# Two 64-row down projections side by side in the array, and down projections taken by pairs of experts, in an fp32 MoE kernel

## The chip, the cores and the metric

The kernel runs on one core of a Trainium2 chip. The metric is the device time of one execution in microseconds (us). Before the change the median of three runs is 179.05 us (178.6 to 180.64). The engines are TensorE (PE, matmuls; PEld is its weight load), VectorE (DVE), ScalarE (ACT), GpSimd (POOL) and SyncE (SP, which here only issues DMAs).

## The reference, cut to what matters

Two layers over x of shape 4 x 256 x 256 (1024 tokens of 256 channels), all in fp32. Each layer gates x with a bidirectional linear scan over time and feeds the result h to a feed-forward part. In the first layer that part is a shared gated MLP of width 704 and a mixture of eight experts of width 176, two experts per token, each expert with 320 slots. The second layer has a small MLP and needs the first layer's output.

```python
x = x + L0_ffn(wkv(x, k, w0, u0, cond), ...)
x = x + L1_ffn(wkv(x, k, w1, u1, cond), ...)
# in L0_ffn, E, K, I, J = 8, 2, 176, 704:
C = ceil(T * K / E * 1.25)                       # 320 slots
buf = zeros((E, C, d)).at[e_flat, safe_pos].set(x_flat[tok])
gate, up = split(einsum('ecd,edm->ecm', buf, w_up_gate), [I])
out_buf = einsum('eci,eid->ecd', silu(gate) * up, w_down)
y = zeros((T, d)).at[tok].add(w * out_buf[e_flat, safe_pos])
```

## The kernel before, in words

Everything runs on one core, each engine with an instruction list written out by hand, and semaphores between them. The work has three stages.

First, until about 80 us, the scans of layer 0, the router, and three quarters of the shared MLP. Tokens are scattered into `slots_in` in device memory by POOL's indirect DMAs.

Second, the experts. SP loads a pair of experts' slots (640 rows) into `buf` in two DMAs, a head of two tiles and a rest of three (`load_pair`, L286). PE transposes them in three steps per pair (`slots_T(t)`, t = 3q, 3q+1, 3q+2 for pair q) into the banks `tp0` and `tp1` alternately, ACT copies them to `bufT` (`take_bufT`). `expert_up(e)` makes gate and up in the three banks `hb0` to `hb2`: the intermediate width 176 is cut into 112 (j = 0) and 64 (j = 1). ACT applies silu (`silu`), DVE multiplies (`hidden`) into `hidm`, and each up projection waits with its first matmul for the `hidden` that frees its banks (`chunk_before`). `expert_down(e)` multiplies each of three slot tiles (128, 128 and 64 slots) with two matmuls, the 112-wide part and the 64-wide part; the latter is padded with zeros to 112 rows, so that both have the same shape. The tiles r = 0 and 1 lie in bank `dn0`, r = 2 in `dn1`. ACT copies the banks to `outb` (`take_out(e)`, one copy of 128x512 and one of 64x256) and SP stores them to `slots_out` (`store_expert(e)`, two DMAs, after both copies of that expert).

The order around it: PE does `expert_up(e)`, the transposes due there, then `expert_down(e-1)`. ACT and DVE follow the same order of chunks (a chunk c is one `silu` and one `hidden`; the experts' chunks are 19 to 34). Between the chunks DVE does the scans of layer 1; the table `STEPS1` says how many steps of them stand in front of each chunk, and what is left over (four steps of the last batch row) comes behind chunk 34. SP's list is: load pairs 0 and 1, then per pair q: `load_pair(q + 2)`, `store_expert(2q)`, `store_expert(2q + 1)`.

Third, POOL fetches each token's two expert rows from `slots_out` with 16 indirect DMAs, four per batch row (L403). It waits first for all stores (`written`) and for DVE's last product of layer 1's scans (`q1_ready`). In the meantime PE does the rest of the shared MLP (`shared_up` of chunks 35 to 39, `shared_down(3)`). Then DVE combines (`combine`, L778 and L783), PE transposes (`turn_x1`, L979), and layer 2's MLP runs batch row by batch row to the end.

Of the kernel before, what the change touches and what calls it, by code (L numbers as in the profile page):

```python
# [24 lines left out]
SLOT_TILES = (CAP + P - 1) // P  # L25
EXP30 = 10686474581524.463
# [19 lines left out]
def adaln_ffn(nc, x_cm, x_tm, k_cm, cond, wu, router, sup, sdn, mup, mdn, l1w, out):  # L46
# [3 lines left out]
    with ExitStack() as ctx:  # L50
# [37 lines left out]
        mdn_s = sb("mdn_s", [IA, E, 2, C])  # L88
# [8 lines left out]
        hidm = sb("hidm", [IA, 2, 2, SLOT_TILES * P])  # L97
        outb = sb("outb", [P, 2, 3, C])

        zero = outb[:].rearrange("p k r d -> p (k r d)")[:, 0:512]  # L100
# [34 lines left out]
        tp = [bank(f"tp{i}") for i in range(2)]  # L135

# [82 lines left out]
        mo_ready = sem("mo_ready")  # L219
        mo_taken = sem("mo_taken")  # L220
        written = sems("written", 2)
# [19 lines left out]

        def got_of(b, j, i):
            g = got if b < 2 else got2
            return g[:, j, (b % 2) * TB + i]

        def store_expert(sp, e):
            sp.wait_ge(mo_taken, 2 * (e + 1))
            rows = slots_out[e * CAP:(e + 1) * CAP]
            sp.dma_start(rows[0:2 * P].rearrange("(r p) d -> p r d", p=P), outb[:, e % 2, 0:2]).then_inc(written[e % 2], 16)
            sp.dma_start(rows[2 * P:CAP], outb[0:CAP - 2 * P, e % 2, 2]).then_inc(written[e % 2], 16)  # L250

        @block.sync
        def _(sp):
# [27 lines left out]
            sp.dma_start(mdn_s[:, :, 0], mdn[:, 0:IA].rearrange("e i d -> i e d")).then_inc(ld_mdn, 16)  # L281
            sp.dma_start(mdn_s[0:IB, :, 1], mdn[:, IA:I].rearrange("e i d -> i e d")).then_inc(ld_mdn, 16)
# [26 lines left out]
        def _(pool):  # L309
# [65 lines left out]
            pads = (hid[JR:P, :, JC], sdn_s[JR:P, JC], hidm[IB:IA, :, 1], mdn_s[IB:IA, :, 1], hidm[0:IB, :, 1, CAP:], hidm[:, :, 0, CAP:])  # L375
# [20 lines left out]
            pool.wait_ge(written[0], 32 * (E // 2))  # L396
            pool.wait_ge(written[1], 32 * (E // 2))
# [15 lines left out]
        def _(act):  # L413
# [63 lines left out]
            def silu(c):  # L477
# [4 lines left out]
                kind, _, j = chunks[c]  # L482
# [5 lines left out]
                elif j == 0:  # L488
                    src, dst = bank0[0:IA, 0:CAP], gate_a[0:IA, c % 2]
                else:  # L490
                    src, dst = bank0[P - IB:P, 0:CAP], gate_a[0:IB, c % 2]
                nc.scalar.activation(dst, src, ACT.Silu).then_inc(silu_ready, 1)  # L492

            def take_bufT(t):
# [5 lines left out]
                src = tp[t % 2][:, 0:n * CH * P].rearrange("p (c s) -> p c s", c=CH)  # L500
                nc.scalar.copy(dst, src).then_inc(bufT_ready, 1)

            def take_out(e):
                if e >= 2:
                    act.wait_ge(written[e % 2], 32 * (e // 2))
                act.wait_ge(mo_ready, 2 * e + 1)
                nc.scalar.copy(outb[:, e % 2, 0:2], dn[0][:].rearrange("p (r d) -> p r d", r=2)).then_inc(mo_taken, 1)
                act.wait_ge(mo_ready, 2 * e + 2)
                nc.scalar.copy(outb[0:CAP - 2 * P, e % 2, 2], dn[1][0:CAP - 2 * P, 0:C]).then_inc(mo_taken, 1)
# [13 lines left out]
            for t in range(3):  # L523
                take_bufT(t)
            for e in range(E + 1):
                turned_pair = e % 2 == 0 and e + 2 < E
                t = 3 * (e // 2 + 1)
                if e < E:
                    scales(nearly + 2 * e)
                    silu(nearly + 2 * e)  # L530
                    scales(nearly + 2 * e + 1)
                    silu(nearly + 2 * e + 1)
                if turned_pair:
                    take_bufT(t)
                    take_bufT(t + 1)
                if e % 2 == 1 and e + 1 < E:
                    take_bufT(3 * (e + 1) // 2 + 2)
                if e >= 1:
                    take_out(e - 1)
            scales(nlate)  # L540
            for c in range(nlate, nchunks):
                silu(c)
# [524 lines left out]
```

## Time and profile before

| what | value |
|---|---|
| median of three runs | 179.05 us |
| the profiled execution's time | 179.44 us |
| its span, first to last instruction | 177.7 us |
| busy: PE, DVE, ACT, POOL | 144.6, 134.6, 71.2, 69.2 us |
| mean granted clock of PE | 0.987 of 2.4 GHz |

The share of busy time is an average over stages with different limits. PE is nearly full from 83.8 to 145 us, DVE is nearly full in parts of it. A "pass" below is one MATMUL record: an fp32 matmul leaves two, an fp32 transpose one. Starts are in us from the span's start. The name of a tile tells the bank or buffer; `dn`, `tp`, `hb` and `dk` are banks of PSUM, where `dk` is the fourth of the `hb` list.

### The profile page before, as it was taken

The numbers are of one execution on the slowest core, as the hardware profiler recorded it, in microseconds if no ns is written. First come the engines' busy times: TensorE is split into PE (matmuls) and PEld (weight loads), VectorE is DVE, ScalarE is ACT, GpSimd is POOL, SyncE is SP. The second block draws the span as 40 slices with busy tenths as digits, with TensorE's granted clock in tenths as the row PEclk, the third lists the DMA queues.
The fourth block names the chain that finished last, engine by engine and source line by source line (L and its number), as shares of the span: only waits on it lengthen the run. The fifth ranks groups of instructions, "written<-read, shape, count | busy, mean of one in ns | idle before, by whom it ended". The sixth has DMA issues, their size and how long they took to land.

```text
span 177.7 us, 2207 instructions
## 1 busy us (share of the span) xinstructions
PE 144.6 (81%) x666; PEld 117.6 (66%) x666; DVE 134.6 (76%) x293; ACT 71.2 (40%) x168; POOL 69.2 (39%) x83
## 2 busy tenths in 40 slices
PE   0000297799999969995999999899999977999992
PEld 0000285688898858883777877677788856878781
DVE  0899979999998996724499969967589434787624
ACT  3699374454053005223427534623633201232330
POOL 5388022732487770560050050050002577762130
PEclk9999999789999999999999999999999999999998
DMA  4999999995002320129702072012104033332111
GB/s 96 255 340 369 395 413 258 194 279 200 1 31 96 111 87 32 37 48 331 281 1 74 3 221 74 30 44 76 61 17 148 30 116 90 112 101 89 59 59 59
DMA packets 14843, 23.61 MB, mean 133 GB/s; under 512 B 1974, under 2 KB 10375, under 8 KB 14704
## 3 DMA queue, kind: packets, MB, share of 16 engines
q1 hardware_dynamic: 13296, 19.49, 35.1%
q0 software_dynamic: 1536, 3.99, 7.1%
q8 instruction: 5, 0.08, 0.2%
q14 instruction: 6, 0.05, 0.1%
HBM read 15.29 MB, written 8.39 MB: 133 GB/s over the span
## 4 chain that ended last, share of the span: by engine, by line
PE 40%; DVE 33%; issue 9%; DMA 7%; POOL 7%; ACT 2%; SPq 0%; DVEq 0%; POOLq 0%; ACTq 0%
PE hb L833 23%; PE dn L833 10%; DVE euk L647 9%; POOL ek L403 4%; DVE df L604 4%; DVE nf L604 3%; PE tp L847 3%; DVE euk L639 2%; DMA buf<-slots_in 2%; DMA ekv<-slots_out,get_at 2%; DMA cond_s<-cond 2%; POOL ekv L403 2%; PE tp L923 2%; PE dk L833 2%; DVE df L597 1%
## 5 line engine op out<-in xcount | busy, mean ns | idle before, releaser
L833 PE MATMUL hb<-xc,sup_s 128*128 128x256 f32 x176 | 43.1, 404 | 2.3 <-DVE hid L684 2.3
L833 PEld LDWEIGHTS hb<-xc,sup_s 128*128 128x128 f32 x176 | 35.3, 204 | 8.2 <-DVE hid L684 3.1
L492 ACT ACTIVATE gate_a<-hb 128x256 f32<-128x256 f32 (+3 forms) x40 | 16.1, 403 | 35.5 <-PE hb L833 28.3
L343 POOL TENSOR_TENSOR euv<-euv,nf 128x512 f32<-128x512 f32 x6 | 7.8, 1296 | 55.6 <-DVE nf L604 55.6
L833 PE MATMUL hb<-bufT,mup_s 128*112 128x320 f32 (+1 forms) x96 | 27.3, 434 | 1.0 <-issue 0.5
L647 DVE RECIPROCAL euk<-euk 128x256 f32<-128x256 f32 x16 | 26.8, 1714 | 0.0
L847 PE MATMUL tp<-turn,xc 128*128 128x136 f32 x32 | 5.5, 325 | 22.4 <-DVE xc L656 22.4
L833 PEld LDWEIGHTS hb<-bufT,mup_s 128*112 128x112 f32 (+1 forms) x96 | 17.1, 181 | 9.1 <-issue 1.7
L833 PE MATMUL dn<-mdn_s,hidm 112*128 112x256 f32 x96 | 22.1, 380 | 0.0
L833 PE MATMUL dn<-sdn_s,hid 128*128 128x256 f32 x96 | 21.7, 381 | 0.1
L355 POOL DMA_INDIRECT slots_in<-htok,put_at x16 | 16.3, 1019 | 10.2 <-DVE put_at L729 5.8
L847 PEld LDWEIGHTS tp<-turn,xc 128*128 128x128 f32 x32 | 5.0, 225 | 22.9 <-issue 20.9
L833 PEld LDWEIGHTS dn<-sdn_s,hid 128*128 128x128 f32 x96 | 18.0, 190 | 2.8 <-DVE hid L684 0.5
L833 PEld LDWEIGHTS dn<-mdn_s,hidm 112*128 112x128 f32 x96 | 17.8, 190 | 2.7 <-issue 0.3
L684 DVE TENSOR_TENSOR hidm<-hb,gate_a 112x320 f32<-112x320 f32 (+1 forms) x16 | 7.6, 483 | 11.1 <-ACT gate_a L492 11.0
L684 DVE TENSOR_TENSOR hid<-hb,gate_a 128x256 f32<-128x256 f32 (+1 forms) x24 | 9.5, 412 | 4.6 <-ACT gate_a L492 4.5
L604 DVE TENSOR_TENSOR_SCAN df<-dk,df,gd 128x255 f32<-128x255 f32 x16 | 11.0, 724 | 0.9 <-ACT gd L445 0.9
L604 DVE TENSOR_TENSOR_SCAN nf<-dk,nf,gn 128x255 f32<-128x255 f32 x16 | 11.0, 731 | 0.1
L337 POOL TENSOR_TENSOR euv<-euk,k 128x512 f32<-128x512 f32 x8 | 10.2, 1274 | 0.4 <-DVE euk L613 0.4
L597 DVE TENSOR_TENSOR_SCAN df<-dk,ek 128x256 f32<-128x256 f32 x16 | 10.1, 668 | 0.0
L597 DVE TENSOR_TENSOR_SCAN nf<-dk,ekv 128x256 f32<-128x256 f32 x16 | 10.0, 661 | 0.0
L403 POOL DMA_INDIRECT ek<-slots_out,get_at x8 | 7.7, 956 | 5.6 <-DVE euk L660 3.5
(107 smaller groups left out, 203.1 us busy)
## 6 DMA issues: line engine op xcount, KB each, us to landing
mup_s<-mup SPq DMA_DIRECT2D x4, 704.0 KB, 15.3
slots_in<-outb SPq DMA_DIRECT2D x10, 256.0 KB, 9.2
slots_out<-outb SPq DMA_DIRECT2D x8, 256.0 KB, 2.2
buf<-slots_in SPq DMA_DIRECT2D x4, 384.0 KB, 4.7
k<-k_cm SPq DMA_DIRECT2D x4, 256.0 KB, 3.8
xc<-x_cm SPq DMA_DIRECT2D x4, 256.0 KB, 8.3
sup_s<-sup SPq DMA_DIRECT2D x2, 512.0 KB, 8.7
xt<-x_tm SPq DMA_DIRECT2D x1, 1024.0 KB, 11.0
```

The source lines that it names most:

```text
L337: nc.gpsimd.tensor_tensor(euv[:, n % 2], euk[:, l, b], k[:, b], ALU.mult).then_inc(euv_ready, 1)
L343: nc.gpsimd.tensor_tensor(euv[:, n % 2], euv[:, n % 2], nf[:], ALU.add).then_inc(num_ready[n], 1)
L355: nc.gpsimd.indirect_dma_start(out=slots_in, out_offset=bass.IndirectOffsetOnAxis(ap=put_at[:, j, n:n + 1], axis=0), in_=htok[:, n], in_of ...
L403: nc.gpsimd.indirect_dma_start(out=got_of(b, j, i), out_offset=None, in_=slots_out, in_offset=bass.IndirectOffsetOnAxis(ap=get_at[:, j, b ...
L492: nc.scalar.activation(dst, src, ACT.Silu).then_inc(silu_ready, 1)
L597: nc.vector.tensor_tensor_scan(fwd[:, c], d, src[:, b, c], 0.0, ALU.mult, ALU.add).then_inc(fwd_done, 1)
L604: nc.vector.tensor_tensor_scan(rev(both[:, c, 0:T - 1]), d, rev(gained[:, c, 0:T - 1]), both[:, c, T - 1:T], ALU.mult, ALU.add).then_inc(b ...
L639: after(tick(nc.vector.tensor_tensor(eu, eu, df[:], ALU.add)))
L647: nc.vector.reciprocal(eu[:, c], eu[:, c]).then_inc(den_ready, 1)
L684: nc.vector.tensor_tensor(dst, up, g, ALU.mult).then_inc(hid_ready, 1)
L833: return nc.tensor.matmul(dst, w, m, start=first, stop=last)
L847: last = nc.tensor.matmul(tp[i][:, at:at + P + E], xc[:, b, c, i * P:(i + 1) * P], turn[:, c], start=c == 0, stop=c == CH - 1, skip_group_ ...
```

## The change

The width-64 parts of two experts e = 2q and 2q + 1 now stand in the two halves of one tile: `hidt` and `mdn_t` hold the even expert's 64 rows in partitions 0 to 63 and the odd one's in 64 to 127. The weights of the odd experts' second part are laid out with gate and up exchanged, so that `silu` and `hidden` write there. The zero padding of the 64-wide part is gone. `hidm` holds four experts' 112-wide parts.

The down projection is cut into `down_main(e)` (three matmuls over 112 rows) and `down_ends(q)` (six matmuls over 64 rows for a pair, even and odd expert in turn, each to another bank than its neighbour). The six slot tiles of a pair lie in three banks, `eb = dn0, dn1, tp1`: dn0 the even expert's tiles 0 and 1, tp1 the odd expert's tiles 0 and 1, dn1 both tiles 2. One `take_out(q)` per pair copies the three banks in the order tp1, dn0, dn1, each 128x512. Both experts' stores wait for all three copies. Since tp1 is taken by the down projections, transposes from t = 6 on use tp0 alone. A main part is done two experts behind its up projection instead of one, and the ends of a pair behind the main part of its odd expert; in front of the last two main parts stands one shared up projection (chunk 35).

```diff
-        mdn_s = sb("mdn_s", [IA, E, 2, C])
+        mdn_s = sb("mdn_s", [IA, E, C])
+        mdn_t = sb("mdn_t", [P, E // 2, C])
...
+        eb = dn + tp[1:]
...
+        def turned_in(t):
+
+            return tp[t % 2 if t < 6 else 0]
+
+        def turned_behind(e):
+
+            q = e // 2
+            behind = (3 * q + 2, 3 * q + 3) if e % 2 == 0 else (3 * q + 4,)
+            return [t for t in behind if t < 3 * (E // 2)]
...
         def store_expert(sp, e):
-            sp.wait_ge(mo_taken, 2 * (e + 1))
+            at, rest = ((0, 2), (4, 3))[e % 2]
+            sp.wait_ge(mo_taken, SLOT_TILES * (e // 2 + 1))
...
+            for i in range(2):
+                sp.dma_start(mdn_t[i * IB:(i + 1) * IB], ends[i]).then_inc(ld_mdn, 16)
...
-            pool.wait_ge(written[0], 32 * (E // 2))
-            pool.wait_ge(written[1], 32 * (E // 2))
+            pool.wait_ge(written, 32 * E)
...
+            def take_out(q):
+                if q >= 1:
+                    act.wait_ge(written, 64 * q)
+                for i in OUT_ORDER:
+                    act.wait_ge(mo_ready[i], q + 1)
+                    nc.scalar.copy(outb[:, 2 * i:2 * i + 2], eb[i][:].rearrange("p (r d) -> p r d", r=2)).then_inc(mo_taken, 1)
...
-                    pe.wait_ge(bufT_ready, t - 1)
+                    pe.wait_ge(bufT_ready, t - 1 if t <= 6 else t)
...
+            def down_main(e):
+                q = e // 2
...
+                pe.wait_ge(hid_ready, nearly + 2 * e + 1)
                 for r in range(SLOT_TILES):
...
+                    nc.tensor.matmul(dst, hidm[:, e % 4, r * P:(r + 1) * P], mdn_s[:, e],
+                                     start=half == 0, stop=False, skip_group_check=True)
...
+            def down_ends(q):
+                pe.wait_ge(hid_ready, nearly + 4 * q + 4)
+                down_end(2 * q, 2).then_inc(half_ready, 1)
+                down_end(2 * q + 1, 0)
+                down_end(2 * q, 0)
+                down_end(2 * q + 1, 1).then_inc(mo_ready[2], 1)
+                down_end(2 * q, 1).then_inc(mo_ready[0], 1)
+                pe.wait_ge(half_ready, q + 1)
+                down_end(2 * q + 1, 2).then_inc(mo_ready[1], 1)
+
+            slots_T(0)
+            slots_T(1)
+            for e in range(E):
+                expert_up(e)
+                turns = turned_behind(e)
+                for t in turns[:1]:
                     slots_T(t)
...
+                if e >= 2:
+                    down_main(e - 2)
+                for t in turns[1:]:
+                    slots_T(t)
+                if e >= 2 and e % 2 == 1:
+                    down_ends(e // 2 - 1)
+            shared_up(nlate)
+            down_main(E - 2)
+            down_main(E - 1)
+            down_ends(E // 2 - 1)
```

On PE, from the first transposes of slots to the down projection of expert 1, the kernel before has this order. `hb<-bufT,mup_s` is an up projection (of expert 0, 1 and 2 in turn), `tp<-ident,buf` transposes, `dn<-mdn_s,hidm` a whole down projection.

```order
L923 MATMUL tp<-ident,buf 128x128 x10
L833 MATMUL hb<-bufT,mup_s 112x320 x4
L833 MATMUL hb<-bufT,mup_s 128x320 x2
L923 MATMUL tp<-ident,buf 128x128 x8
L833 MATMUL hb<-bufT,mup_s 112x320 x4
L833 MATMUL hb<-bufT,mup_s 128x320 x2
L923 MATMUL tp<-ident,buf 128x128 x2
L833 MATMUL dn<-mdn_s,hidm 128x256 x6
L833 MATMUL hb<-bufT,mup_s 112x320 x4
L833 MATMUL hb<-bufT,mup_s 128x320 x2
L923 MATMUL tp<-ident,buf 128x128 x8
L833 MATMUL dn<-mdn_s,hidm 128x256 x6
```

The same place after the change, from the up projection of expert 1 to the first ends (`mdn_t,hidt`); main parts are `mdn_s,hidm`.

```order
L849 MATMUL hb<-bufT,mup_s 112x320 x4
L849 MATMUL hb<-bufT,mup_s 128x320 x2
L939 MATMUL tp<-ident,buf 128x128 x4
L849 MATMUL hb<-bufT,mup_s 112x320 x4
L849 MATMUL hb<-bufT,mup_s 128x320 x2
L939 MATMUL tp<-ident,buf 128x128 x2
L971 MATMUL dn<-mdn_s,hidm 128x256 x3
L939 MATMUL tp<-ident,buf 128x128 x4
...
L971 MATMUL tp<-mdn_s,hidm 128x256 x2
L971 MATMUL dn<-mdn_s,hidm 128x256
```

Between the up projections of experts 1 and 2 no down projection stands any more, only transposes; the first main part comes behind the up projection of expert 2, the second behind that of expert 3.

Behind the up projection of expert 7, PE had two whole down projections and then the shared part:

```order
L833 MATMUL dn<-mdn_s,hidm 128x256 x12
L833 MATMUL hb<-xc,sup_s 128x256 x18
L833 MATMUL dn<-sdn_s,hid 128x256 x6
```

Now the main part of expert 5, the ends of pair 2, a shared up projection, the main parts of experts 6 and 7 and the ends of pair 3 stand there (tp and dn alternate with the two halves):

```order
L971 MATMUL tp<-mdn_s,hidm 128x256 x2
L971 MATMUL dn<-mdn_s,hidm 128x256
L976 MATMUL dn<-mdn_t,hidt 128x256
L976 MATMUL tp<-mdn_t,hidt 128x256
...
L849 MATMUL hb<-xc,sup_s 128x256 x4
L971 MATMUL dn<-mdn_s,hidm 128x256 x3
L971 MATMUL tp<-mdn_s,hidm 128x256 x2
L971 MATMUL dn<-mdn_s,hidm 128x256
L976 MATMUL dn<-mdn_t,hidt 128x256
L976 MATMUL tp<-mdn_t,hidt 128x256
...
L849 MATMUL hb<-xc,sup_s 128x256 x14
```

The last stores of both experts hang on the end of this second piece, where they hung on 12 matmuls. On SP's queue the rows are the same in both kernels, load of pair q + 2, then the stores of experts 2q and 2q + 1; what moved is the count of copies that the first store of a pair waits for, from the even expert's own two to the pair's three.

## Rows read from the trace of the kernel before

**Rows 1.** Chain that ended last: start us, us, what.

```profile
87.29 0.87 PE tp L923 x8
...
91.61 2.59 PE dn L833 x12
94.20 3.26 PE hb L833 x12
...
126.23 3.25 PE hb L833 x12
...
129.96 0.07 DVE hidm L684
...
137.64 0.76 DVE euk L660
138.53 0.75 issue
139.28 1.01 POOL ek L403
...
153.37 3.28 DMA ekv<-slots_out,get_at
```

**Rows 2.** Timeline of SP's queue: start us, us, engine, line, operation.

```profile
94.63 0.36 SPq L249 DMA_DIRECT2D slots_out<-outb  x1
...
102.28 0.59 SPq L290 DMA_DIRECT2D buf<-slots_in  x1
...
135.27 0.36 SPq L249 DMA_DIRECT2D slots_out<-outb  x1
135.67 0.48 SPq L250 DMA_DIRECT2D slots_out<-outb  x1
```

**Rows 3.** DMA issues: xcount, KB each, median us to landing.

```profile
slots_out<-outb SPq DMA_DIRECT2D x8, 256.0 KB, 2.2
...
buf<-slots_in SPq DMA_DIRECT2D x4, 256.0 KB, 3.5
...
slots_out<-outb SPq DMA_DIRECT2D x8, 64.0 KB, 2.0
```

**Rows 4.** Timeline of PE: start us, us, xpasses, [idle before <-releaser].

```profile
32.25 6.27 PE L833 MATMUL hb<-xc,sup_s 128*128 128x256 f32 x20 [2.35 <-DVE hid L684]
...
94.04 3.43 PE L833 MATMUL hb<-bufT,mup_s 128*112 128x320 f32 x12
...
106.81 3.40 PE L833 MATMUL hb<-bufT,mup_s 128*112 128x320 f32 x12
...
114.14 3.46 PE L833 MATMUL hb<-bufT,mup_s 128*112 128x320 f32 x12 [0.46 <-DVE hidm L684]
...
129.29 5.54 PE L833 MATMUL dn<-mdn_s,hidm 112*128 112x256 f32 x24
134.68 7.93 PE L833 MATMUL hb<-xc,sup_s 128*128 128x256 f32 x36
...
147.47 0.74 PE L979 MATMUL tp<-ident,xt 128*128 128x128 f32 x4 [1.93 <-DVE xt L783]
```

**Rows 5.** Timeline of DVE in front of the up projection of expert 2.

```profile
89.20 3.35 DVE L647 RECIPROCAL euk<-euk 128x256 f32<-128x256 f32 x2
...
93.37 0.88 DVE L684 TENSOR_TENSOR hidm<-hb,gate_a 112x320 f32<-112x320 f32 x2
```

**Rows 6.** Timeline of ACT, the last expert's copies.

```profile
134.07 0.59 ACT L507 COPY outb<-dn 128x512 f32<-128x512 f32 x1 [1.61 <-PE dn L833]
134.88 0.37 ACT L509 COPY outb<-dn 64x256 f32<-64x256 f32 x1 [0.22 <-PE dn L833]
```

**Rows 7.** Costliest groups of the page: busy us, mean ns of one.

```profile
L833 PE MATMUL dn<-mdn_s,hidm 112*128 112x256 f32 x96 | 22.1, 380 | 0.0
```

**Rows 8.** Windows of PE: A:B, us, busy (x), PEclk, DMA share, GB/s.

```profile
33.00:33.50 0.50, 0.50 (x3) 0.61 1.16 160
...
36.50:37.00 0.50, 0.50 (x4) 0.97 1.02 215
```

More of the change, by code:

```diff
@@ L522, in _ @@
                         nc.scalar.activation(dth[:, b0 * TB:b1 * TB], dtop[:, b0 * TB:b1 * TB], ACT.Tanh, scale=0.5).then_inc(dth_ready, 1)
[L523 to L533, printed above, removed]
-                    take_bufT(t)
[L535 to L539, printed above, removed]
+            take_bufT(0)
+            take_bufT(1)
+            for e in range(E):
+                for c in range(nearly + 2 * e, nearly + 2 * e + 2):
+                    scales(c)
+                    silu(c)
+                for t in turned_behind(e):
+                    take_bufT(t)
+                if e % 2 == 1 and e >= 3:
+                    take_out(e // 2 - 1)
             scales(nlate)
-            for c in range(nlate, nchunks):
+            silu(nlate)
+            take_out(E // 2 - 1)
+            for c in range(nlate + 1, nchunks):
                 silu(c)
@@ L922, in slots_T @@
                         at = (c * n + k_) * P
[L923 removed]
+                        last = nc.tensor.transpose(turned_in(t)[:, at:at + P], buf[:, q % 2, 2 * i + k_, c * P:(c + 1) * P], ident[:])
                 last.then_inc(btp_ready, 1)
@@ L944, in expert_down @@
                 for r in range(SLOT_TILES):
-                    if e >= 1 and r != 1:
-                        pe.wait_ge(mo_taken, 2 * (e - 1) + (1 if r == 0 else 2))
-                    for j in range(2):
-                        last = mm(dn[r // 2][:, (r % 2) * C:(r % 2 + 1) * C], hidm[:, e % 2, j, r * P:(r + 1) * P],
-                                  mdn_s[:, e, j], j == 0, j == 1)
-                    if r >= 1:
-                        last.then_inc(mo_ready, 1)
-            for t in range(3):
-                slots_T(t)
@@ L955, in _ @@
-            for e in range(E + 1):
-                turned_pair = e % 2 == 0 and e + 2 < E
-                t = 3 * (e // 2 + 1)
-                if e < E:
-                    expert_up(e)
-                if turned_pair:
-                    slots_T(t)
-                    slots_T(t + 1)
-                if e % 2 == 1 and e + 1 < E:
-                    slots_T(3 * (e + 1) // 2 + 2)
-                if e >= 1:
-                    expert_down(e - 1)
-            for u in range(nlate, nchunks):
+                    bank_, half, dst = down_tile(e, r)
@@ new lines, in _ @@
+            for e in range(E):
+                expert_up(e)
+                turns = turned_behind(e)
+                for t in turns[:1]:
+                    slots_T(t)
+                if e >= 2:
[8 more added lines that the diff above has]
+            down_ends(E // 2 - 1)
@@ L969, in _ @@
+            for u in range(nlate + 1, nchunks):
                 shared_up(u)
@@ L1037, in _lay_out @@
     mg, mu = m[:, :, :I], m[:, :, I:]
-    mup = np.concatenate([mg[..., :IA], mu[..., :IA], mu[..., IA:], mg[..., IA:]], 2)
+    mains = np.concatenate([mg[..., :IA], mu[..., :IA]], 2)
+    ends = np.stack([np.concatenate((mu[e, :, IA:], mg[e, :, IA:])[::1 if e % 2 == 0 else -1], 1) for e in range(E)])
+    mup = np.concatenate([mains, ends], 2)
     return {
```

68 lines of the change are left out of this document (38 added, 30 removed).

## The prediction

> **What bounds the kernel now.** I read the chain of waits first. From the first expert projection to the last one it is nearly all TensorE (PE): an up projection of an expert is 12 passes in 3.25 us, a down projection 12 passes in 2.59 us (0.216 us a pass), eight transposing passes 0.87 us [rows 1]. An fp32 matmul shows as two passes. Behind the up projection of expert 7 the chain leaves PE: its last hidden product (129.96) releases 7.7 us of VectorE (DVE) scans and reciprocals, the last of them at 137.64, and that releases POOL, whose sixteen gathers from slots_out start at 139.28 and go on by 1.26 us each [rows 1]. The rest of the span hangs on the gathers. So two things must be there before POOL may start: DVE's product (138.4) and every store of outb. The second is close behind: the last store is issued at 135.67 and lands 2.0 later, at 137.7 [rows 2, 3], only 0.7 before DVE. PE has no part in this end, and afterwards it even waits 1.93 us for the first gathered rows [rows 4]. The reader should take this from the rows: a saving on PE is worth only what it brings forward the last up projection or the last store, whichever is later.
>
> **The change, part by part.**
> Per pair of experts, 24 passes of down projections become 12 passes over 112 rows and 12 over 64 rows. The first 12 cost what they cost now, 2.59. The others stand two passes to a matmul, A (rows 0 to 63) and B (rows 64 to 127) in turn, and passes start in order. If the halves overlap, A's second pass runs with B's first, B's second with the next A's first: seven slots for twelve passes, 7 x 0.216 = 1.51. A pass takes 380 ns from start to end at a spacing of 216 [rows 7], so if the array must empty on going to halves and back, each switch costs 380 - 216 = 164 ns. I take a set of ends as 1.51 + 0.33 = 1.84; bounds are 1.51 (no emptying) and 2.59 to 2.92 (no overlap). The saving is 0.75 a pair. The Trainium skill, "TensorEngine Tiling (Array Packing)", Key Properties, says that changing the tiling mode drains the engine; no row of before shows a switch. By that rule the sum below stands, without it it would be 1.3 less.
>
> Now the order, with a count on PE.
> - Up projection 2. Its banks hang on the hidden product of expert 1, and that stands on DVE behind a reciprocal (89.20) and a product: it starts at 93.37, and PE starts up 2 at 94.04, as soon as it is there [rows 4, 5]. Before, down 0 (2.59) filled that time; now it stands behind up 2, and PE idles about 2 us. Up 2 starts at 94.04 in both. The transposes regrouped in front of it cost nothing for the same reason.
> - To up 4: 94.04 + up 3.25 + T5 0.22 + main 0 1.30 + T6 0.44 + up 3 3.25 + T7 0.44 + main 1 1.30 + ends 1.84 = 106.1. Before it was 106.81 [rows 4]: a lead of 0.7.
> - The load of pair 3 on SP's queue. Before, it went out at 102.28, behind the stores of experts 0 and 1 [rows 2]. Now both pairs of stores wait for three copies of ACT behind the first ends. A copy of 128x512 takes 0.59 [rows 6]; three in a row, the first some 0.35 before PE is done, end 1.25 behind it: 107.3. Four issues at about 0.45 (0.40 between the last two of before [rows 2]) and the load goes out at 109.1, and lands 3.5 later [rows 3], 112.6. PE wants it for T9 at 106.1 + 3.25 + 0.22 + 1.30 = 110.85: a new wait of 1.7. Up 5 starts at 113.05; before 114.14 [rows 4], where a wait of 0.46 on DVE stood. A faster landing gives back at most some 0.5, for then DVE's product is the gate as in before.
> - To the end of up 7: up 5 3.25, T10 0.44, main 3 1.30, ends 1.84, up 6 3.25, T11 0.22, main 4 1.30, up 7 3.25 = 14.85, so 127.9, against 129.5: a lead of 1.6. DVE's last product moves with it, to 136.8. It is no longer the gate.
> - Behind up 7, before: two downs, 5.18 [rows 4], last copy done at 135.25 [rows 6]. Now: main 5 1.30, ends 1.84, a shared up projection 8 x 0.216 = 1.73 put in between, mains 6 and 7 2.59, ends 1.84 = 9.30, so PE is done at 137.2. Three copies: 138.45. Both experts' stores, four issues where two stood: the last goes out 1.35 later, 139.8, and lands 2.0 later [rows 3], 141.8. POOL takes 0.89 from its release (138.40) to the first gather (139.28) [rows 1]: 142.7. That is 3.4 later than now.
> - The other parts I cost at nothing: the third load of down weights goes out among loads whose first reader, the first down projection, comes after 90 us; POOL clears less padding; a hidden product at rows 64 to 127 has the shape of one at rows 0 to 63; ACT's three wide copies a pair replace two wide and two narrow ones (1.8 us against 1.9 by [rows 6]). Their cover is ACT's waiting for PE; behind the last ends there is none, and there the copies are counted above.
>
> Everything behind the first gather moves by the 3.4. What PE still has to do before it needs gathered rows, 28 passes of shared up projections and 12 of a down tile, ends at 137.2 + 8.6 = 145.8, near 146.3 with the half microsecond that it already waits for hidden products there; the rows come at 147.47 + 3.4 = 150.9 [rows 4], so PE idles some 4.6 us where it idled 1.9. There is a price for that in this trace: PE idled 2.35 us before 32.25 [rows 4], and the granted clock was at half (1.2 of 2.4 GHz) from 33.1 to 36.5 us [rows 8]; the 1.93 us did not bring this. Half the clock for 3.4 us costs at most 1.7 us of passes, nothing where it falls into the idle time, and PE has about 0.35 to give. I take 0.5.
>
> Sum: 3.4 + 0.5 = 3.9 on the profiled span of 177.7, 181.6; the profiled run's time was 1.7 above its span, 183.3, and it was 0.4 above the median. 179.05 + 3.9 = **183.0**.
>
> **The rivals.**
> - *The halves don't overlap* (the change does not do what it says): ends are 2.59, 0.75 more in each of four sets, and every set lies ahead of the last store: +3.0, 186.0 (187 with emptying). For it: no row of before shows two passes of this engine at once on different rows. Against: weight loads already run beside passes.
> - *The ends cost less*: six slots and no emptying, 1.30 a set, 0.54 less four times: 180.9. The Trainium skill, same page, Theoretical Speedup, gives up to 2x for a contraction of 64 or less, which is these 1.30; no run here shows it yet. Against it in rows: passes are in order, and neighbours of a set use the whole array, so the first and last slot are half empty.
> - *Not slower*: a pass over 64 rows takes half a slot, as the transposing pass (0.109 [rows 1]) does, though for half the columns. Seven half slots are 0.76 a set, 1.08 less four times: 179.05 + 3.4 - 4.3 = 178.1, with emptying 179.4. It decides below about 1.0 us a set: then the last store lands where DVE's product stands now. For it speaks only that row.
> - *The clock stays full*: 182.5, and nothing else changes. If it falls wholly on work: 184.2.
>
> **How the numbers follow.** Forecast (overlap, the last store gates, with or without the clock) 0.63, between 181.2 (no emptying, full clock) and 184.2. No overlap 0.23. Cheaper ends 0.08. Half slots 0.04. Something else 0.02. About 1%, 1.8 us, is what a measurement of this kernel can tell from no change. Slower by over 1% (above 180.8) is the forecast, no overlap and half of the cheaper ends, less a little for a landing faster than taken: 0.87. Within 1%: 0.10. Faster: 0.03. The range leaves out part of no overlap and the two cheap cases: 181.0 to 186.3.
>
> **What would show it.** Right: 64-row ends of a pair span about 1.8 us on PE; up 2 starts at 94.0 after an idle of some 2 us; a wait for buf before T9 near 111; up 7 ends near 128; the last of four stores goes out near 139.8; POOL's first gather is released by the landing of stores, not by DVE, near 142.7, and PE idles over 4 us before the first transposes of xt. Wrong: ends of 2.6 us (rival one), or a gather released by DVE at 137 (then the store path was overpriced and the change gains up to 1.6 us). My weakest steps are the 1.84 and the landing of four stores at once, of which before shows only two.

## The result, and the profile after

The changed kernel takes 181.87 us (median of four runs, 181.36 to 184.06), the kernel before 179.71 in the same series (178.6 to 180.64, four runs). The ratio is 1.0139 [1.0087, 1.0192]: slower by some 2.2 to 2.5 us. The forecast was 183.0, in a range of 181.0 to 186.3. Medians and ranges here are over all runs; some runs fell into a slower state of the chip, and the ratios, with their 95% intervals, leave those out.

| profiled execution | before | after |
|---|---|---|
| its time, its span | 179.44, 177.7 | 181.43, 179.4 |
| start of the first transposes of xc | 20.92 | 19.57 |
| start of up projection 0, of up projection 2 | 83.83, 94.04 | 82.45, 92.63 |
| first gather | 139.28 | 140.58 |
| busy: PE, DVE, ACT, POOL | 144.6, 134.6, 71.2, 69.2 | 142.0, 134.1, 70.5, 67.3 |
| mean granted clock | 0.987 | 0.979 |

The granted clock of after in 40 slices, from its page:

```profile
PEclk9999999699999999999999999999999996999999
```

PE does 2.6 us less and the kernel is slower; the clock has two dips, the second of them new. The whole difference of the spans is in four stretches: 1.35 won before the first transposes of xc, 0.06 up to up projection 2, 2.71 lost from there to the first gather (47.95 where it was 45.24), 0.4 lost behind it (38.8 where it was 38.4).

The chain of after that ended last (start us, us, what), at the first ends and at the end of the stores; the first answers to the down projections of [rows 1], the second to the end of [rows 1]:

```profile
102.57 0.43 PE dn L971 x2
103.00 0.41 PE dn L976
...
104.50 3.33 PE hb L849 x12
107.83 3.54 DMA buf<-slots_in
...
135.17 0.43 ACT outb L528
135.65 1.09 ACT outb L528 x2
136.76 0.36 SPq L266
137.16 0.48 SPq L267
137.69 0.59 SPq L266
138.32 1.99 DMA slots_out<-outb
140.31 0.26 issue
140.58 1.01 POOL ek L421
```

Where DVE's reciprocals and product stood at the end of [rows 1], there are now PE's last ends, three copies, four issues and a landing. DVE is done long before:

```profile
135.00 0.75 DVE L674 SCALAR_TENSOR_TENSOR euk<-euv,oscale,euk 128x512 f32<-128x512 f32 x1
```

The same on POOL's timeline, with its idle time and what ended it:

```profile
140.58 1.01 POOL L421 DMA_INDIRECT ek<-slots_out,get_at  x1 [7.45 <-DMA slots_out<-outb]
```

PE's timeline of after (start us, us, passes, idle before and its releaser; compare [rows 4]):

```profile
92.63 3.46 PE L849 MATMUL hb<-bufT,mup_s 128*112 128x320 f32 x12 [1.86 <-DVE hidm L700]
...
102.41 0.59 PE L971 MATMUL dn<-mdn_s,hidm 112*128 112x256 f32 x2
102.93 0.48 PE L976 MATMUL dn<-mdn_t,hidt 64*128 64x256 f32 x1
102.94 0.48 PE L976 MATMUL tp<-mdn_t,hidt 64*128 64x256 f32 x1
103.25 0.38 PE L976 MATMUL dn<-mdn_t,hidt 64*128 64x256 f32 x1
103.26 0.38 PE L976 MATMUL tp<-mdn_t,hidt 64*128 64x256 f32 x1
...
104.43 0.79 PE L849 MATMUL hb<-bufT,mup_s 128*112 128x320 f32 x2
...
111.42 0.66 PE L939 MATMUL tp<-ident,buf 128*128 128x128 f32 x4 [1.99 <-DMA buf<-slots_in]
111.91 3.39 PE L849 MATMUL hb<-bufT,mup_s 128*112 128x320 f32 x12
...
148.69 1.09 PE L1018 MATMUL tp<-ident,xt 128*128 128x128 f32 x4 [4.03 <-DVE xt L799]
149.57 3.67 PE L849 MATMUL dn<-sdn_s,hid 128*128 128x256 f32 x12
```

The fp32 matmuls of the two halves start 0.01 us apart, and a set of twelve passes takes 104.43 - 102.93 = 1.50. (The row at 104.43 shows only the first two passes of the up projection behind it.) Up projection 2 idles 1.86 us for DVE, the new wait for pair 3's slots is 1.99, and the idle time before the first gathered rows is 4.03 instead of 1.93. The clock goes with the last of these (windows of PE of after: A:B, us, busy (passes), granted clock, DMA share, GB/s):

```profile
146.00:148.00 2.00, 0.00 (x0) 1.00 0.47 131
148.00:150.00 2.00, 1.31 (x5) 0.50 0.21 66
150.00:151.00 1.00, 1.00 (x4) 0.50 0.46 131
```

### The profile page after: what moved, and what is told of

Same layout as the page of the kernel before. It is cut to its first block, busy times and chain, and to the rows that moved or that the text cites. A ratio compares the mean times of both kernels' runs of the same rounds, so it can differ in the third digit from the quotient of the medians.

```text
span 179.4 us, 2197 instructions
## 1 busy us (share of the span) xinstructions
PE 142.0 (79%) x666; PEld 113.9 (63%) x666; DVE 134.1 (75%) x293; ACT 70.5 (39%) x164; POOL 67.3 (37%) x81
## 4 chain that ended last, share of the span: by engine, by line
PE 42%; DVE 25%; DMA 10%; POOL 9%; issue 8%; ACT 3%; SPq 1%; DVEq 0%; POOLq 0%; ACTq 0%
PE hb L849 24%; DVE euk L661 7%; POOL ek L421 4%; POOL ekv L421 4%; PE dn L849 4%; DMA buf<-slots_in 4%; PE dn L971 3%; PE dn L976 3%; DVE nf L618 3%; PE tp L863 3%; DVE df L618 2%; DMA ekv<-slots_out,get_at 2%; PE tp L971 2%; PE tp L939 2%; DMA cond_s<-cond 2%
## 5 line engine op out<-in xcount | busy, mean ns | idle before, releaser
L849 PE MATMUL hb<-xc,sup_s 128*128 128x256 f32 x176 | 43.6, 406 | 2.2 <-DVE hid L700 2.2
L849 PE MATMUL dn<-sdn_s,hid 128*128 128x256 f32 x96 | 22.6, 392 | 0.1
L849 PEld LDWEIGHTS dn<-sdn_s,hid 128*128 128x128 f32 x96 | 18.8, 198 | 3.1 <-DVE hid L700 0.5
L374 POOL DMA_INDIRECT slots_in<-htok,put_at x16 | 16.3, 1018 | 10.2 <-DVE put_at L745 5.8
L463 ACT ACTIVATE gd<-df,gain 128x255 f32<-128x255 f32 x16 | 7.9, 517 | 6.6 <-DVE df L611 6.3
L521 ACT COPY bufT<-tp 128x512 f32<-128x512 f32 (+1 forms) x12 | 6.1, 516 | 9.0 <-PE tp L939 8.9
L700 DVE TENSOR_TENSOR hidm<-hb,gate_a 112x320 f32<-112x320 f32 x8 | 3.9, 487 | 7.6 <-ACT gate_a L512 7.5
```

What stands on the lines that cost most here:

```text
L374: nc.gpsimd.indirect_dma_start(out=slots_in, out_offset=bass.IndirectOffsetOnAxis(ap=put_at[:, j, n:n + 1], axis=0), in_=htok[:, n], in_of ...
L463: nc.scalar.activation(dst[:, c, 0:T - 1], fwd[:, c, 0:T - 1], ACT.Copy, scale=gain[:, l, b, c:c + 1]).then_inc(scaled, 1)
L700: nc.vector.tensor_tensor(dst, up, g, ALU.mult).then_inc(hid_ready, 1)
L849: return nc.tensor.matmul(dst, w, m, start=first, stop=last)
```

## The experiments

Each is a change to the changed kernel (or, where said, to the kernel before). The last two columns are of the profiled execution: up projection 2 to first gather ("the stretch" below), and first gather to the end of the span.

| kernel | median (lowest to highest, runs) | before, same series | ratio to before | up 2 to gather | gather to end |
|---|---|---|---|---|---|
| before | | | | 45.24 | 38.4 |
| after | 181.87 (181.36 to 184.06, 4) | 179.71 | 1.0139 [1.0087, 1.0192] | 47.95 | 38.8 |
| b_pads_late | 178.29 (177.53 to 179.16, 6) | 180.21 | 0.9909 [0.986, 0.9959] | 45.24 | 37.9 |
| a_clear | 185.12 (183.27 to 187.28, 6) | 180.21 | 1.0243 [1.0178, 1.0308] | 48.35 | 40.3 |
| a_inturn | 185.32 (184.34 to 186.3, 2) | 180.21 | 1.0299 [1.0211, 1.0387] | 49.93 | 39.9 |
| a_load | 182.62 (181.8 to 183.69, 6) | 180.21 | 1.0158 [1.0108, 1.0208] | 47.73 | 39.3 |
| a_split | 181.81 (180.59 to 183.72, 6) | 180.09 | 1.0101 [1.0055, 1.0147] | 46.69 | 39.2 |
| a_behind | 182.16 (181.04 to 183.01, 6) | 180.09 | 1.0132 [1.0091, 1.0173] | 47.08 | 39.2 |
| a_busy | 181.8 (181.46 to 183.81, 6) | 180.09 | 1.013 [1.0084, 1.0177] | 47.75 | 37.9 |
| a_all | 180.15 (178.23 to 183.52, 12) | 180.09 | 0.9989 [0.9953, 1.0025] | 45.89 | 39.3 |
| a_near | 180.29 (178.26 to 181.04, 12) | 179.56 | 1.0025 [0.9983, 1.0068] | 45.89 | 39.2 |
| a_near_steps | 175.49 (174.4 to 176.88, 6) | 179.56 | 0.9792 [0.9734, 0.985] | 42.73 | 38.15 |
| b_pads_steps | 176.87 (175.85 to 178.03, 6) | 179.56 | 0.9868 [0.9817, 0.9918] | 43.70 | 37.9 |

### Where do the 1.35 us at the start come from?

The prediction put the smaller zero padding at nothing. b_pads_late leaves the down projections as in the kernel before and only moves three of the six pads (the large one of mdn_s among them) on POOL behind its second bonus product, where they wait for DVE's product of it.

```diff
-            for i, pad in enumerate(pads):
+            for i, pad in enumerate(pads[:3]):
+                clear(i, pad)
...
+                    if b == 0:
+                        pool.wait_ge(euv_ready, 2)
+                        for i in range(3, len(pads)):
+                            clear(i, pads[i])
```

> The kernel before, with the zeroing of the down weights' padding (48x2048, 1.80 us on POOL) and the two small paddings behind it moved behind POOL's second multiply of layer 0. Theory A: that zeroing held back one VectorE operation by 1.1 us at 14 us (cap of euk, 1.47 us in before, 0.40 in after), and everything behind it. Then the first TensorE transposes start 1.1 us earlier (19.8 instead of 20.9), and the kernel takes 1.1 us less, 0.994 of before. Rival: the earlier start of the changed kernel is jitter of the first load (2.99 us against 3.27), then this run is within 0.3 us of before.

It gained 0.9%, and its first transposes start at 19.58. Its stretch is that of the kernel before, and behind the gather it is 0.5 shorter. The rows of POOL and DVE (timelines, start us, us), of the kernel before:

```profile
13.43 1.80 POOL L378 MEMSET mdn_s<- 48x2048 f32 x1
...
14.04 1.47 DVE L613 TENSOR_SCALAR euk<-euk 128x512 f32<-128x512 f32 x1
```

Of b_pads_late on DVE:

```profile
13.76 0.40 DVE L620 TENSOR_SCALAR euk<-euk 128x512 f32<-128x512 f32 x1
```

The same DVE instruction takes 1.47 beside the memset and 0.40 without it, and the whole chain of scans up to the first transposes hangs on it. That is 1.07 of the 1.35. The instruction also starts 0.28 earlier in b_pads_late, ahead of the moved memset, and the rival in the expectation accounts for this part: the load that the chain begins with took longer in the kernel before (chains of before and of after):

```profile
1.26 3.27 DMA cond_s<-cond
```

```profile
1.25 2.99 DMA cond_s<-cond
```

In the thirteen traces this load takes 2.98 to 3.38 us (3.38 in a_load) whatever the kernel, so the 0.28 is not the change's doing. The reverse, a_clear, puts a memset of that size back into the changed kernel (its target, part of buf, is written later anyway).

```diff
-            pads = (hid[JR:P, :, JC], sdn_s[JR:P, JC], hidm[:, :, CAP:], hidt[:, :, CAP:])
+            pads = (hid[JR:P, :, JC], sdn_s[JR:P, JC], hidm[:, :, CAP:], hidt[:, :, CAP:],
+                    buf[0:IA - IB].rearrange("p k r d -> p (k r d)")[:, 0:E * C])
```

> The changed kernel with one more zeroing on POOL, 48x2048, of a buffer not yet in use, at the place where the kernel before zeroed its weights' padding. Theory A: the cap of euk takes about 1.3 us instead of 0.40 and the kernel takes 0.9 to 1.1 us more than the changed one, about 182.8. Rival (jitter of the first load): no difference.

Its rows on POOL:

```profile
12.98 1.80 POOL L398 MEMSET buf<- 48x2048 f32 x1
```

And on DVE:

```profile
13.75 1.31 DVE L628 TENSOR_SCALAR euk<-euk 128x512 f32<-128x512 f32 x1
```

The first transposes start at 20.47, 0.90 later, as expected. So in both directions 0.9 to 1.1 us of the start are shown to be the memset. By the ratios to before it takes 1.9 us more than after, more than the 0.9: in its profiled execution the clock was at half for 6.8 us twice (31.0 to 37.8 and 150.4 to 157.3), where after has 3.4 us twice. Why its clock fell for longer is open.

### What does a set of ends cost, and why?

a_inturn keeps the operations and takes the three ends of the even expert first, then the three of the odd one, so that neighbours in the order stand on the same half.

```diff
                 down_end(2 * q, 2).then_inc(half_ready, 1)
-                down_end(2 * q + 1, 0)
                 down_end(2 * q, 0)
-                down_end(2 * q + 1, 1).then_inc(mo_ready[2], 1)
                 down_end(2 * q, 1).then_inc(mo_ready[0], 1)
+                down_end(2 * q + 1, 0)
+                down_end(2 * q + 1, 1).then_inc(mo_ready[2], 1)
```

> The changed kernel with each pair's six 64-row matmuls in the order even, even, even, odd, odd, odd, so that neighbours use the same rows, except at the one border. Theory B (neighbours on different rows run at once, in six slots): a set takes 2.2 to 2.6 us on TensorE instead of 1.5, every one of four sets is 0.7 to 1.1 longer, and the last store, the gather and the end move by about 3 to 4 us, to about 185.5. Rival (64-row passes are simply short): a set stays at 1.5 us and nothing moves.

PE's timeline of a_inturn at the same place:

```profile
104.70 0.91 PE L976 MATMUL dn<-mdn_t,hidt 64*128 64x256 f32 x3
105.24 0.48 PE L976 MATMUL tp<-mdn_t,hidt 64*128 64x256 f32 x1
105.45 0.38 PE L976 MATMUL dn<-mdn_t,hidt 64*128 64x256 f32 x1
105.56 0.38 PE L976 MATMUL tp<-mdn_t,hidt 64*128 64x256 f32 x1
...
106.73 2.68 PE L849 MATMUL hb<-bufT,mup_s 128*112 128x320 f32 x9
```

The set takes 2.03 instead of 1.50, and the stretch to the first gather is 2.0 longer. Full overlap needs the alternating order; that is shown. But the 2.2 to 2.6 that I expected did not come: tp is the odd half alone, and its first pass (105.24) starts ahead of the even half's fourth (105.45), although in the program all six of the even half stand first. Each half goes on with its own passes at 0.21, the other beside it as soon as its first is let in. It has two runs only; by the ratios it takes 2.9 us more than after, and its profiled execution has a further dip of the clock at 82.4 to 85.9.

### Load, stores, and the last part on PE

a_load issues the loads of pairs 2 and 3 ahead of all stores.

```diff
+            load_pair(2)
+            load_pair(3)
             for q in range(E // 2):
-                if q + 2 < E // 2:
-                    load_pair(q + 2)
```

> The changed kernel with the load of pair 3 issued ahead of the stores of pair 0 on SP's queue. Theory C: the wait of 1.99 us for buf in front of the transposes near 111 us goes away; TensorE then waits for VectorE's hidden product at the next up projection instead, which is due 0.5 to 1.0 us before the present start of up projection 5, so the last up projection, the last store and the end come 0.4 to 0.8 us earlier, 181.2. Rival: the whole 1.99 us comes back, 179.9.

The wait of 1.99 for buf is gone. In its place stand two others (PE's timeline of a_load):

```profile
112.44 0.63 PE L939 MATMUL tp<-ident,buf 128*128 128x128 f32 x4 [0.94 <-ACT bufT L521]
...
113.71 3.46 PE L849 MATMUL hb<-bufT,mup_s 128*112 128x320 f32 x12 [0.64 <-ACT bufT L521]
```

With one transposing bank left, T9 must wait for ACT's copy of T8, and that copy stands behind a silu. Of the 2 us only 0.22 arrives at the first gather: too little to be seen in the median, and no more than the stretch differs between kernels that have the same order up to there. In a_busy below the wait for buf was 1.44 and the stretch 47.75, in a_clear 2.38 and 48.35. What the early loads are worth is thus not shown to be more than nothing.

a_split stores the banks as they are copied, both 64-row rests in one DMA: three issues a pair instead of four, and only the small one behind the last copy.

```diff
+            for n, (i, at) in enumerate(((1, 4), (0, 0))):
+                sp.wait_ge(mo_taken, SLOT_TILES * q + n + 1)
+                sp.dma_start(rows[i, 0:2 * P].rearrange("(r p) d -> p r d", p=P), outb[:, at:at + 2]).then_inc(written, 16)
+            sp.wait_ge(mo_taken, SLOT_TILES * (q + 1))
+            sp.dma_start(rows[:, 2 * P:CAP].rearrange("k s d -> s k d"), outb[0:CAP - 2 * P, 2:4]).then_inc(written, 16)
```

> The changed kernel with the stores of a pair issued as each bank is copied (odd expert's tiles behind the first copy, even expert's behind the second), and the two 64-row rests in one DMA behind the third: three issues a pair, one behind the last copy. Theory D (the last of four stores gates the gather): the last store goes out 1.5 us earlier, POOL's first gather starts 1.3 to 1.6 us earlier, and the kernel takes about 1.4 less, 180.4. The load of pair 3 goes out 1 us earlier too, worth up to 0.5. Rival (VectorE's product gates it, the stores are cover): no difference.

Its last store goes out at 137.13, 1.75 nearer to up projection 2 than in after, and lands 2.49 later instead of 1.99; the stretch is 1.26 shorter. Some 0.25 of this is not the tail: the earlier stores let the load of pair 3 go out earlier, PE waits 0.96 for ACT's `bufT` in front of T9 and no longer for buf, as in a_load. SP's queue of a_split:

```profile
136.15 0.87 SPq L266 DMA_DIRECT2D slots_out<-outb  x2
137.13 0.59 SPq L268 DMA_DIRECT2D slots_out<-outb  x1
```

a_behind moves the shared up projection (chunk 35) from in front of the last mains to behind the last ends.

```diff
-            shared_up(nlate)
             down_main(E - 2)
             down_main(E - 1)
             down_ends(E // 2 - 1)
```

> The changed kernel with the shared up projection (8 passes, 1.9 us) behind the ends of the last pair instead of in front of the last two main parts. Theory D: the last store comes 1.9 us earlier, less a wait for banks in front of the last main parts of 0.5 to 1.0 us (their banks are copied 0.8 us after the ends of pair 2): gather and end 0.9 to 1.4 earlier, 180.8. Rival (the bank wait eats all): no difference.

PE's timeline of a_behind shows what the moved 1.73 us had covered, a wait for ACT to empty the bank of the ends before:

```profile
130.38 1.53 PE L970 MATMUL dn<-mdn_s,hidm 112*128 112x256 f32 x6 [0.89 <-ACT outb L528]
```

So 0.87 of the 1.73 arrives. The two ratios, 1.0101 and 1.0132, can't be told from that of after; what these two edits bring is read from the profiled executions.

### The clock behind the gathers

a_busy fills PE's idle time before the first gathered rows with nine useless matmuls.

```diff
+            for _ in range(9):
+                mm(hb[0][:, 0:C], hid[:, 0, 0, 0:P], sdn_s[:, 0], True, True)
```

> The changed kernel with nine more matmuls (18 passes, 3.9 us, of no use to the result) on TensorE in its idle time before the first gathered rows. Theory E: the granted clock, at half from about 148 to 151.4 us after 4.0 us of idle time, stays full; the passes between 148.7 and 151.4 run in half the time, and the end comes 0.3 to 1.0 us earlier, 181.3. Rival: the time behind the first gathered rows is set by POOL's gathers and VectorE, so the clock costs nothing and the end stays or is up to 0.2 later.

A window of PE of a_busy, and the twelve passes behind the first transposes of xt on PE's timeline:

```profile
148.00:150.00 2.00, 1.78 (x9) 1.00 0.41 123
```

```profile
150.28 2.75 PE L849 MATMUL dn<-sdn_s,hid 128*128 128x256 f32 x12
```

The clock stays full where after had 0.50, and the twelve passes take 2.75 where after has 3.67. PE keeps these 0.9 us to its last projection, and gather to end is 37.9, 0.9 less. So the idle time's price through the clock is shown in the profiled executions, by these rows more than by the length of the stage: with a full clock there, the other kernels have 37.9 to 38.4 from gather to end, and a_all 39.3, where PE waits three times for DVE's xt (0.20, 0.43 and 0.35). The median is that of after: in the profiled run a dip of the clock near 33 us lasted 6.8 us (3.4 in after), and the first gather came 0.9 later (141.51). The added matmuls run only later and have no part in that; the medians leave open how much of the 0.9 is left on average.

### All together, and where the time then goes

a_all is a_load, a_split and a_behind in one.

> The changed kernel with the load of pair 3 first, the stores by banks and the shared up projection behind, together. Theory D: the last store goes out near 135, the gather starts near 137.6 and is then gated by VectorE and the stores about equally; the kernel takes 2.9 us less than the changed one, about 179.0, near the kernel before. Rival (the chain of VectorE was the bound all the time): no better than 181.

It takes as long as the kernel before (0.9989), and its interval lies wholly below that of after: here the medians too show what the tail up to the last store had cost. The gain at the start is in this figure: in the stretch, 0.65 of the 2.71 are left. 2.06 of the stretch are won, where a_split and a_behind add up to 2.13; a_load adds nothing to them, since a_split had already taken its piece. a_near, on top of a_all, takes each main part one expert behind its up projection again, and the ends directly behind the odd expert's main part (and `take_out` in ACT's list with them), so that something fills PE's idle time before up projection 2.

```diff
-                for t in turns[:1]:
+                ahead = len(turns) if e <= 2 else 1
+                for t in turns[:ahead]:
...
-                if e >= 2:
-                    down_main(e - 2)
-                for t in turns[1:]:
-                    slots_T(t)
-                if e >= 2 and e % 2 == 1:
+                if e >= 1:
+                    down_main(e - 1)
+                if e >= 2 and e % 2 == 0:
...
-            down_main(E - 2)
+                for t in turns[ahead:]:
+                    slots_T(t)
```

> The changed kernel with the load of pair 3 first, the stores by banks, the shared up projection behind, and the main parts one expert behind their up projection, as the whole down projections were before (main 0 again stands in front of up projection 2, the ends of pair 0 behind main 1, and so on). Theory F (the changed kernel loses by where the down projections stand, and VectorE's products then set the pace): the idle 1.86 us in front of up projection 2 shrinks to under 1, the last up projection starts no earlier than before, because up projections 4 and 5 wait for hidden products, and the first gather is released by VectorE again, 45 us after the start of up projection 2: the same time as the kernel before with late paddings, 178.3. Rival (PE time saved is time gained): 3 us less than that, 175.5.

The idle time before up projection 2 fell to 0.57, but the stretch stayed at 45.89. PE's timeline of a_near shows new waits, one of 0.51 for ACT's `bufT` in front of main 1 and two for DVE's hidden products:

```profile
108.33 1.34 PE L848 MATMUL hb<-bufT,mup_s 128*128 128x320 f32 x4 [0.67 <-DVE hidt L699]
...
113.87 3.45 PE L848 MATMUL hb<-bufT,mup_s 128*112 128x320 f32 x12 [0.60 <-DVE hidm L699]
```

And DVE's last product, which POOL waits for, is late again (137.03 where after had it at 135.00). It ends at 137.78, the last store has landed at 136.56, and the first gather starts at 138.57, so DVE is the gate once more:

```profile
137.03 0.75 DVE L673 SCALAR_TENSOR_TENSOR euk<-euv,oscale,euk 128x512 f32<-128x512 f32 x1
```

The scan steps that `STEPS1` puts in front of each hidden product fit the old pace of PE. a_near_steps changes that table alone, from its twentieth entry on:

```diff
-1, 1, 1, 0, 3, 0, 2, 1, 4, 1, 0, 0, 1, 0, 2, 0
+2, 0, 1, 0, 4, 0, 1, 0, 1, 1, 3, 0, 2, 0, 3, 1
```

> The same with the table STEPS1 changed (more of VectorE's scan steps in front of chunks where it idled, fewer in front of those that up projections 4 and 5 wait for, two fewer left for the end). Theory F: VectorE's order was what hid the saving, so now the last up projection starts about 2 us earlier and the first gather 3 us earlier: about 175.0. Rival (halves in the array save nothing that matters): as b_pads_steps within 0.5.

It takes 175.49, 2.1% less than the kernel before and 4.8 less than a_near. Of the 5.1 us between the two profiled spans, 0.9 lie ahead of up projection 2, which no longer waits for DVE, 3.2 in the stretch up to the first gather (45.89 to 42.73), and 1.1 behind it, where the clock had fallen in a_near and did not here. The chain of a_near_steps at the first gather:

```profile
131.65 2.49 DMA slots_out<-outb
134.14 0.41 issue
134.55 1.01 POOL ek L421
```

The last store is the gate again, with the first gather 6 us earlier than in after. Its profiled execution has a mean granted clock of 1.00; others of its runs have 0.98 (175.49 is over all six).

The control gives the kernel before the same two things that have nothing to do with the halves, the late pads and a table of its own:

```diff
-1, 1, 1, 0, 3, 0, 2, 1, 4, 1, 0, 0, 1, 0, 2, 0
+2, 0, 1, 0, 3, 1, 2, 0, 4, 0, 1, 1, 1, 0, 2, 0
```

> Control: the kernel before with late paddings, and a table STEPS1 of its own, chosen in the same way. Theory F: without the halves TensorE is full between the up projections, so a better order of VectorE's steps gives only about 1 us, until the last store gates: about 177.2. Rival: it gains as much as a_near_steps, 175.

It takes 176.87. Its chain at the first gather shows that here, too, the last store has become the gate:

```profile
133.44 2.01 DMA slots_out<-outb
...
135.48 0.75 issue
136.23 1.01 POOL ek L410
```

So of the 4.1 us that a_near_steps is below the kernel before, 2.7 need no halves. The halves with all that goes with them are worth 1.4 by the medians and 0.97 in the stretch (1.72 counted from up projection 0, for with half of a down projection in front of it up projection 2 starts 0.75 earlier); the two intervals overlap. The control lacks the early loads and the stores by banks, of which some could be had without halves, and each kernel has a table chosen for it; how much of the 1.4 the halves alone bring is not shown. Since the clock moves each run, runs of one mean clock say more: at 1.0, 174.49 (one run) against 175.85 and 176.08, at 0.99, 174.4 and 174.71 against 176.63 (one run), at 0.98, 176.27 to 176.88 against 177.12 to 178.03. At each clock the version with halves is below the other, by 1.1 to 2.1 us.

## Why the prediction was right, and where it was not

Forecast and measured, counted from the start of up projection 0, so that the start (below) is out of it:

| step | forecast | measured |
|---|---|---|
| up 2 starts, its idle time | 10.2, some 2 | 10.18, 1.86 |
| up 4 starts | 22.3 | 22.0 |
| load of pair 3 goes out | 25.3 | 25.4 |
| wait before T9 | 1.7 | 1.99 |
| up 5 starts | 29.2 | 29.5 |
| PE done with the last ends | 53.4 | 53.0 |
| last store goes out | 56.0 | 55.9 |
| it lands | 2.0 later | 1.99 later |
| first gather | 58.9 | 58.1 |
| idle time before gathered rows | 4.6 | 4.03 |

- **The main claim, right.** The gate went over from DVE's product to the last store, and SP's pairwise stores and the longer tail on PE put it 2.7 us later in the stretch. The two waits were named with their places. a_split and a_behind take pieces of the tail away and shorten the stretch by 1.26 and 0.87, and with both, in a_all, 2.06 of the 2.71 come back. a_load takes the wait for buf away, but its 0.22 is within what the stretch scatters.
- **The set of ends, oversized.** 1.84 by "seven slots and two switches of 0.164"; measured 1.50 from its first pass to the first one behind it, which is six slots of 0.216 and 0.20. But part of the switching falls on the neighbours. The last main pass in front is followed after 0.31 instead of 0.22 (it starts at 102.62, as the second of the row at 102.41), and the first pass behind is followed after 0.36 instead of 0.27 (0.79 less the 0.43 of one pass, in the row at 104.43; the kernel before has 0.31 at its step from a down to an up projection, its first two passes there taking 0.74). With these 0.18 a set costs 1.68, six slots and 0.38. So the size of the switches, 0.33 in the forecast, was about right, and the seventh slot was the error. The reason given for it, that the first and last are half empty because starts are in order, failed: both halves' passes start together. In that term the rival with the cheaper ends was right, in its slots, and the forecast in that a switch costs something. The Trainium skill, "TensorEngine Tiling (Array Packing)", Theoretical Speedup, has up to two times for a contraction of 64; the trace agrees: the twelve passes take six slots, 1.30 of the 2.59, before switches. Its rule that a change of mode drains the array (Key Properties) fits the slots at both ends of a set: 0.31 and 0.32 (102.93 to 103.25) on going in, 0.31 and 0.36 on going back, about 0.2 each way.
- **What four cheaper sets gained did not reach the gather.** They gave 0.16 each, 0.6 in all. The longer wait for T9 ate the first (up 5 is 0.24 later than forecast, where up 4 had been 0.3 ahead), the other three bring PE 0.4 ahead by the last ends, and the slower tail ate most of that: from the end of PE to the last issue 2.9 us instead of 2.6, since the issues take 0.40, 0.53 and 0.63 (137.16, 137.69, 138.32) instead of 0.45 each. The three copies end 1.31 behind PE; the forecast's 1.25 does not follow from its own terms, for three of 0.59 with the first 0.35 ahead make 1.42, and it came near because the copies overlap a little (135.17 and 135.65). The first gather is 0.74 ahead of forecast, 0.63 of it from the next point.
- **POOL's start, oversized.** The 0.89 from release to gather was read behind a release by DVE [rows 1]; in after it is 0.26 (140.31 to 140.58) behind the landing of a store. The kind of releaser does not settle it: in b_pads_steps a store's landing at 135.45 releases POOL, and the first gather starts 0.78 later (136.23); a_near has 0.79 behind DVE's product, a_near_steps 0.41 behind a landing. b_pads_steps waits for the two semaphores `written[0]` and `written[1]` as the kernel before does, the changed kernels for one. Which part of the wait costs the 0.5 us is open; the term was taken over from another wait list and another last event.
- **The paddings, wrong.** "POOL clears less padding" was costed at nothing, because only POOL's own time was looked at. Beside the 48x2048 memset a DVE instruction stood still for 1.07 us, on the path to the first transposes: that much of the 1.35 won is the padding, shown by b_pads_late and in reverse (0.90) by a_clear. The other 0.28 is the first load, which happened to be slower in the profiled execution of the kernel before. The kernel before has this cost in its trace (1.47 for a 128x512 tensor_scalar that takes 0.4 elsewhere), and the prediction could have read it.
- **The clock, right in kind.** Idle time of 4.03, then the granted clock at half from about 148 to 151.3: 0.4 us from first gather to end by the spans of before and after, 0.9 by a_busy against after, 0.5 in the forecast. In before PE waited 0.35 more for DVE's xt at 159.35, which hides part of the price in the first of these.

The sum in the profiled spans: forecast +3.9, measured +1.7; the difference is the 1.35 at the start (1.07 the padding, 0.28 the first load), 0.74 in the middle and 0.1 behind the gather. The medians, at +2.2, stand nearer to the forecast than the spans do, and the series had the kernel before at 179.71 where the forecast started from 179.05. So the sign and the gate were argued rightly; that the number fell within 1.1 us owes something to this, which is luck.

## What to carry to other kernels

- Less work on the busiest engine pays only if it moves the gate of the next stage (here the last store, and behind it DVE's last product) forward. Work pooled by pairs holds back whatever is queued behind the pair's wait, loads for the next pair too; and after a change of pace on PE the table that orders DVE must be fitted again, which alone was worth 3.2 us of the stretch between a_near and a_near_steps, where a_near_steps and b_pads_steps, with and without halves, are 0.97 apart.
- Look at what a memset on POOL stops on DVE, not only at how long it runs, and put it where DVE has no operation of the kind that waits.

## What the runs showed of the hardware that I had not expected

- Two 64-row fp32 passes on the two row halves start 0.01 us apart, and each half goes on for itself at 0.21 us a pass; in a_inturn one half started ahead of passes that stand earlier in the program on the other half. Going to halves and back costs about 0.4 us in all: 0.2 within the set of twelve passes (1.50 for six slots of 0.216) and 0.09 each on the pass in front of it (0.31 instead of 0.22) and the one behind (0.36 instead of 0.27).
- A write-only memset on POOL (13.43 to 15.23) holds a DVE tensor_scalar on 128x512 fp32 from SBUF to SBUF: 1.47 us (before), 1.31 (a_clear), 0.40 (without it), shown by three kernels. The Trainium skill, "SBUF — State Buffer", section "SBUF: two separate sides", has the port pair that DVE and GpSimd share as a lock that one of them holds for its whole instruction while the other stands still, where DVE's operation runs in a mode that takes both port pairs. The trace agrees: the memset starts first, and the DVE instruction ends 0.28 behind the end of the memset in before (15.51, 15.23) and in a_clear (15.06, 14.78). In which mode it ran, no trace shows.
- Before the first gathered rows the granted clock fell to half in every profiled execution with an idle time of PE of 2.35 to 4.11 (a_behind 2.35, a_near 2.69, a_split 3.04, after 4.03, a_clear 4.11 among them) and in none with 0.22 to 1.97 (a_busy 0.22, a_near_steps 1.48, before 1.93, b_pads_late 1.97). Near 31 us the idle time doesn't sort them: it fell behind 2.35 (before) and 2.25 (after), not behind 3.59 (a_behind) and 3.56 (a_near_steps). It also fell near 83 in a_load, a_inturn and a_all, not in after. What decides there is open. The price is plain: in the series of a_near_steps the kernel before takes 178.5 to 178.85 in its three runs at a mean clock of 1.0, and 179.56 to 180.57 in all but one (181.28) of those at 0.980 or 0.981, more than some of the edits move. That is why several medians here say less than the stretches.
